# Layer-norm statistics of x taken three batches ahead, the gate bias split joined by DMA, and a reordered end of the scan

## The diff under test

Statistics of x go three batches ahead (`AHEAD`), in a function of their own, `look_ahead`; `step` now makes h, its statistics and their aggregation of one batch in a row. The parts of the gate's bias are no longer mixed on DVE with columns of the identity: three DMAs of one row each put them into `bg_rows`. Each batch of x has its own semaphore. The held gate product of batch 2 is divided, half ahead of the scan's first seed and half behind it. In the scan GpSimd does two pieces less, which come later. The verdict's matmul goes ahead of the last gate product; on DVE one bn_stats goes ahead of the verdict's copy, and z of batch 0 ahead of x1 of batch 1.

```diff
         bg_rest = sb("bg_rest", [3, 2, P])
-        bg_mix = sb("bg_mix", [3, P])
         bg_rows = sb("bg_rows", [3, P], BF16)
...
         in_small = sem("in_small")
-        in_x = [sem(f"in_x{k}") for k in range(B // 2)]
+        in_x = [sem(f"in_x{b}") for b in range(B)]
         in_affine = sem("in_affine")
...
         ga_rep_mm = sem("ga_rep_mm")
+        bg_split = sem("bg_split")
         bg_done = sem("bg_done")
...
         N_SETUP_CONST = 11
-        N_X = 4
+        N_X = 2
+        AHEAD = 3
         LOW, GONE = -3.0e38, 3.0e38
...
         RES_FULL = 2
-        RES_IN_SCAN = RES_FULL + 2 * (B - RES_FULL) - 1
+        RES_IN_SCAN = RES_FULL + 2 * (B - 1 - RES_FULL)
+        RES_ALL = RES_IN_SCAN + 2
         Y0_B = (3, 6, 5)
...
             for b in range(B):
-                sp.dma_start(x_all[0:HALF, b, :, :], x_halves[b, 0]).then_inc(in_x[b // 2], 16)
+                sp.dma_start(x_all[0:HALF, b, :, :], x_halves[b, 0]).then_inc(in_x[b], 16)
             sp.dma_start(gb_col[:, 0:1], ln_gamma.unsqueeze(1)).then_inc(in_affine, 16)
...
             sp.dma_start(route_bias_sb[:, :], route_bias.unsqueeze(0).broadcast_to([P, E_T])).then_inc(in_late, 16)
+            sp.wait_ge(bg_split, 1)
+            for part in range(3):
+                sp.dma_start(bg_rows[part:part + 1, :], bg_part[part:part + 1, part, :]).then_inc(bg_done, 16)
             for e2 in range(2):
...
                     if n == 0 and g == 0:
-                        sp.wait_ge(res_done, RES_IN_SCAN + 1)
+                        sp.wait_ge(res_done, RES_ALL)
                         for k in range(EARLY, FIRST):
...
                 for half in range(2):
-                    step += 1
-                    pool.wait_ge(step_in, min(step, SWEEP_STEPS))
-                    residual(b, 256 * half, 256)
-                for half in range(2):
                     if b == B - 1 and half == 1:
                         break
                     step += 1
-                    pool.wait_ge(step_in, min(step, SWEEP_STEPS))
+                    pool.wait_ge(step_in, step)
+                    residual(b, 256 * half, 256)
+                for half in range(2):
+                    if b == B - 1:
+                        break
+                    step += 1
+                    pool.wait_ge(step_in, step)
                     residual_add(b, 256 * half, 256)
 
 
             def prepare_x1(n):
 
                 if n == B - 1:
-                    pool.wait_ge(res_done, RES_IN_SCAN + 1)
+                    pool.wait_ge(res_done, RES_ALL)
                 pool.wait_ge(v_done, n + 1)
...
             prepare_rstd(0)
+            pool.wait_ge(z_done, 1)
+            residual(B - 1, 256, 256)
+            residual_add(B - 1, 0, 256)
             prepare_lo(0, 0)
...
             for b in range(2):
-                act.dma_start(x_all[HALF:P, b, :, :], x_halves[b, 1]).then_inc(in_x[0], 16)
+                act.dma_start(x_all[HALF:P, b, :, :], x_halves[b, 1]).then_inc(in_x[b], 16)
             act.wait_ge(pool_const, 1)
             a.activation(warm[:, 0:1], minus_half[:, 0:1], ACT.Silu)
             act.wait_ge(in_cond, 16)
             a.activation(c_silu[:, :], c_row[:, :], ACT.Silu).then_inc(c_silu_done, 1)
             a.activation(warm[:, 1:2], minus_half[:, 0:1], ACT.Sigmoid)
             for b in range(2, B):
-                act.dma_start(x_all[HALF:P, b, :, :], x_halves[b, 1]).then_inc(in_x[b // 2], 16)
+                act.dma_start(x_all[HALF:P, b, :, :], x_halves[b, 1]).then_inc(in_x[b], 16)
 
...
             v.tensor_copy(c_silu_t[:, :], bank[:, SETUP_B, 0:B]).then_inc(ct_done, 1)
-            dve.wait_ge(pool_const, N_SETUP_CONST)
+            def step(b, par):
+
+                dve.wait_ge(z1_done, b + 1)
+                v.scalar_tensor_tensor(out=h_all[:, b, :, :], in0=row(R_CA1, b), scalar=1.0, in1=h_all[:, b, :, :],
+                                       op0=ALU.add, op1=ALU.mult).then_inc(h_chain, 1)
+                dve.wait_ge(h_chain, b + 1)
+                v.tensor_tensor(h_all[:, b, :, :], h_all[:, b, :, :], row(R_SA, b), ALU.add).then_inc(h_done, 1)
+                dve.wait_ge(h_done, b + 1)
+                spread(lambda j: h_all[:, b, j, :], stats2[:, par], spread2)
+                dve.wait_ge(spread2, b + 1)
+                wait(dve, shape2, b - 1)
+                moments(1, par, stats2, moments2)
+
+            def look_ahead(b, par):
+
+                dve.wait_ge(in_x[b], 16 * N_X)
+                spread(lambda j: x_all[:, b, j, :], stats1[:, par], spread1)
+                dve.wait_ge(spread1, b + 1)
+                wait(dve, shape1, b - 1)
+                moments(0, par, stats1, moments1)
+
             chain(v.tensor_tensor(bg_rest[:, 0, :], bg3[:, :], bg_part[:, 0, :], ALU.subtract))
             chain(v.tensor_copy(bg_part[:, 1, :], bg_rest[:, 0, :]))
             chain(v.tensor_tensor(bg_rest[:, 1, :], bg_rest[:, 0, :], bg_part[:, 1, :], ALU.subtract))
-            v.tensor_copy(bg_part[:, 2, :], bg_rest[:, 1, :])
-            chain(v.tensor_scalar_mul(bg_mix[:, :], bg_part[:, 0, :], ident[0:3, 0:1]))
-            chain(v.scalar_tensor_tensor(out=bg_mix[:, :], in0=bg_part[:, 1, :], scalar=ident[0:3, 1:2], in1=bg_mix[:, :],
-                                         op0=ALU.mult, op1=ALU.add))
-            v.scalar_tensor_tensor(out=bg_rows[:, :], in0=bg_part[:, 2, :], scalar=ident[0:3, 2:3], in1=bg_mix[:, :],
-                                   op0=ALU.mult, op1=ALU.add).then_inc(bg_done, 1)
-            dve.wait_ge(in_x[0], 16 * N_X)
-            spread(lambda j: x_all[:, 0, j, :], stats1[:, 0], spread1)
-            dve.wait_ge(spread1, 1)
-            moments(0, 0, stats1, moments1)
-            spread(lambda j: x_all[:, 1, j, :], stats1[:, 1], spread1)
-            dve.wait_ge(spread1, 2)
-            moments(0, 1, stats1, moments1)
-
+            v.tensor_copy(bg_part[:, 2, :], bg_rest[:, 1, :]).then_inc(bg_split, 1)
+            for b in range(AHEAD):
+                look_ahead(b, b % 2)
             dve.wait_ge(mod_mm, 1)
...
                           .broadcast_to([P, GROUPS, BG, 2 * S])).then_inc(ga_done, 1)
-
-
-            def scale(b, par, has_last):
-
-                if has_last:
-                    dve.wait_ge(spread2, b)
-                dve.wait_ge(z1_done, b + 1)
-                v.scalar_tensor_tensor(out=h_all[:, b, :, :], in0=row(R_CA1, b), scalar=1.0, in1=h_all[:, b, :, :],
-                                       op0=ALU.add, op1=ALU.mult).then_inc(h_chain, 1)
-                if has_last:
-                    moments(1, 1 - par, stats2, moments2)
-
-            def shift(b, par, has_ahead):
-
-                if has_ahead:
-                    dve.wait_ge(spread1, b + 3)
-                dve.wait_ge(h_chain, b + 1)
-                v.tensor_tensor(h_all[:, b, :, :], h_all[:, b, :, :], row(R_SA, b), ALU.add).then_inc(h_done, 1)
-                if has_ahead:
-                    moments(0, par, stats1, moments1)
-
-            def spread_h(b, par):
-                dve.wait_ge(h_done, b + 1)
-                spread(lambda j: h_all[:, b, j, :], stats2[:, par], spread2)
-
-            def step(b, par, has_last, has_ahead):
-                scale(b, par, has_last)
-                if has_ahead:
-                    dve.wait_ge(in_x[(b + 2) // 2], 16 * N_X)
-                    spread(lambda j: x_all[:, b + 2, j, :], stats1[:, par], spread1)
-                shift(b, par, has_ahead)
-                spread_h(b, par)
-
             dve.wait_ge(rows_act, 2)
-            step(0, 0, False, True)
-            step(1, 1, True, True)
-            dve.wait_ge(rows_act, 4)
-            for i in range(0, (B - 4) // 2):
-                step(i * 2 + 2, 0, True, True)
-                step(i * 2 + 3, 1, True, True)
-            step(B - 2, 0, True, False)
-            step(B - 1, 1, True, False)
-            dve.wait_ge(spread2, B)
-            dve.wait_ge(rstd2_done, B - 2)
-            moments(1, 1, stats2, moments2)
-
+            for b in range(B):
+                if b == 2:
+                    dve.wait_ge(rows_act, 4)
+                step(b, b % 2)
+                if b + AHEAD < B:
+                    look_ahead(b + AHEAD, (b + AHEAD) % 2)
 
...
             first_v(slice(2, 4), Y0_B[-1]).then_inc(v_done, 1)
+            dve.wait_ge(x1_part, 2)
+            first_stats(slice(1, 2))
             dve.wait_ge(verdict_mm, 1)
             v.tensor_copy(again[:, :], bank[0:1, SCAN[0], 0:1]).then_inc(verdict, 1)
             dve.wait_ge(v_done, 1)
             first_x1(slice(2, 4)).then_inc(x1_done, 1)
-            dve.wait_ge(x1_part, 2)
-            first_stats(slice(1, 2))
             dve.wait_ge(x1_done, 1)
...
                 dve.wait_ge(x1_done, n + 1)
-                wait(dve, stats3_done, n)
                 for j in range(NT):
...
             prepare_v(1)
-            dve.wait_ge(res_done, RES_IN_SCAN)
-            dve.wait_ge(v_done, 2)
```

(28 more changed lines are left out.)

## The program it belongs to

```python
# x: 8 batches x 512 tokens x 128
mod = (silu(c) @ wmod).reshape(8, 6, 1, 128)          # sa, ca, ga, sb, cb, gb
h  = layernorm(x) * (1 + ca) + sa
# scan block on h
xn = layernorm(h) * ln_gamma + ln_beta
delta = sigmoid(xn @ w_delta + b_delta); B_t = xn @ w_in + b_in
gate  = sigmoid(xn @ w_gate + b_gate)
h_t = tanh((h_(t-1) * delta_t) @ A + B_t)             # 512 steps
attn = (hs @ C) * gate + h
x = x + ga * attn
# expert block: 32 routed experts and 8 zero experts, top 6
h = layernorm(x) * (1 + cb) + sb
x = x + gb * ffn(h)
```

## Where the time went without the edit

| what | value |
|---|---|
| profiled execution, its own time | 385.85 us |
| its span | 384.1 us |
| busy PE, DVE, ACT, POOL | 364.5, 283.1, 247.1, 250.8 us |
| chain that ended last: PE, ACT, DVE, issue, POOL | 82%, 5%, 3%, 2%, 1% |
| DVE busy of each 4 us, 12 to 32 us | 3.93, 3.87, 3.92, 3.90, 3.93 |
| ACT busy of each 4 us, 24 to 36 us | 4.00, 4.00, 4.00 |
| x by ACT's queue, 128 KB each, from issue to landing | 4.8 us |

### Its profile

How to read it: one execution, slowest core, us unless ns; L and a number is a source line. 1 busy time by engine, 2 the same in 40 slices (tenths; PEclk the granted TensorE clock), 3 DMA queues, 4 the chain that set the end, 5 groups by cost and what they waited for, 6 DMA issues and landing times.

```text
span 384.1 us, 6177 instructions
## 1 busy us (share of the span) xinstructions
PE 364.5 (95%) x1754; PEld 285.4 (74%) x1754; DVE 283.1 (74%) x770; ACT 247.1 (64%) x469; POOL 250.8 (65%) x287
## 2 busy tenths in 40 slices
PE   8369999989999999999999999999999999999995
PEld 5244587766868878878888888888878887888883
DVE  5898467466799669676966895598669866967663
ACT  4799766456947675857686577647575757655551
POOL 4687866537968666765766586568656856666562
PEclk9859999999999999999999999999999999999999
DMA  7792000000786951892399039914971695189401
GB/s 224 150 191 42 1 2 0 2 2 14 201 177 156 211 107 34 203 213 51 68 222 208 18 85 222 181 28 106 216 152 29 162 210 102 34 198 212 85 0 30
DMA packets 27627, 43.70 MB, mean 114 GB/s; under 512 B 2813, under 2 KB 8128, under 8 KB 27592
## 3 DMA queue, kind: packets, MB, share of 16 engines
q1 hardware_dynamic: 26856, 42.10, 52.2%
q10 hardware_dynamic: 736, 1.18, 1.0%
HBM read 40.64 MB, written 2.64 MB: 113 GB/s over the span
## 4 chain that ended last, share of the span: by engine, by line
PE 82%; ACT 5%; DVE 3%; issue 2%; POOL 1%; POOLq 0%; DVEq 0%; ACTq 0%
PE bank L1524 23%; PE bank L1526 22%; PE bank L1525 22%; ACT xn_all L662 2%; PE bank L1459 2%; PE bank L1508 2%; PE bank L1407 2%; ACT h_all L654 2%; PE bank L1429 1%; PE bank L1435 1%; PE bank L1412 1%; PE bank L1520 1%; PE bank L1365 1%; PE bank L1544 1%; PE bank L1500 1%
## 5 line engine op out<-in xcount | busy, mean ns | idle before, releaser
L590 POOL TENSOR_TENSOR act_lo<-gu_raw,act_hi 128x512 fp32r<-128x512 f32 x127 | 164.7, 1304 | 89.6 <-ACT act_hi L774 82.4
L1179 DVE TENSOR_TENSOR bank<-gu_raw,bank 128x512 f32<-128x512 f32 x125 | 86.2, 691 | 62.5 <-ACT gu_raw L781 34.8
L774 ACT ACTIVATE act_hi<-gu_raw 128x512 fp32r<-128x512 f32 x128 | 80.4, 628 | 55.2 <-DVE gu_raw L1200 45.3
L781 ACT ACTIVATE gu_raw<-bank 128x512 f32<-128x512 f32 x128 | 75.2, 588 | 45.4 <-PE bank L1526 45.2
L1524 PE MATMUL bank<-h_hi,w_hi 128*128 128x512 f32 x254 | 103.6, 408 | 0.7 <-DVE gu_raw L1200 0.6
L1526 PE MATMUL bank<-h_hi,w_lo 128*128 128x512 f32 x254 | 100.7, 396 | 0.0
L1525 PE MATMUL bank<-h_lo,w_hi 128*128 128x512 f32 x254 | 100.5, 396 | 0.0
L1524 PEld LDWEIGHTS bank<-h_hi,w_hi 128*128 128x128 f32 x254 | 47.9, 188 | 13.2 <-DVE gu_raw L1200 1.6
L1526 PEld LDWEIGHTS bank<-h_hi,w_lo 128*128 128x128 f32 x254 | 47.8, 188 | 11.4
L1525 PEld LDWEIGHTS bank<-h_lo,w_hi 128*128 128x128 f32 x254 | 47.8, 188 | 9.8
L1524 PE MATMUL bank<-act_hi,w_hi 128*128 128x512 f32 x128 | 51.1, 399 | 0.1
(11 more groups left out here) (197 smaller groups left out, 510.1 us busy)
## 6 DMA issues: line engine op xcount, KB each, us to landing
scan_in<-kept_w SPq DMA_DIRECT2D x16, 512.0 KB, 13.1
route_own<-kept_w SPq DMA_DIRECT2D x16, 512.0 KB, 14.0
x_all<-kept_w SPq DMA_DIRECT2D x14, 512.0 KB, 6.0
rows_room<-kept_w SPq DMA_DIRECT2D x14, 512.0 KB, 9.8
gu_raw<-_L_ffn_gate_up_proj_dram SPq DMA_DIRECT2D x4, 512.0 KB, 9.6
rows_room<-kept_w SPq DMA_DIRECT2D x8, 256.0 KB, 7.5
out_dram<-dn_raw SPq DMA_DIRECT2D x15, 128.0 KB, 2.3
x_all<-in_L_attn_x_dram ACTq DMA_DIRECT2D x8, 128.0 KB, 4.8
```

Source lines behind the costliest of these rows:

```text
L590: g.tensor_tensor(act_lo[:, p % 4, :], act4[:, p % 4, :], act_hi[:, p % 4, :].bitcast(F32), ALU.subtract).then_inc(lo_done, 1)
L774: a.activation(act_hi[:, slot, :], act4[:, slot, :], ACT.Identity).then_inc(hi_done, 1)
L781: a.activation(silu_g[:, q % 3, :], bank[:, GATE_B[p % 2], :], ACT.Silu).then_inc(silu_done, 1)
L1179: v.tensor_tensor(bank[:, UP_B[p % 4], :], silu_g[:, q % 3, :], bank[:, UP_B[p % 4], :], ALU.mult).then_inc(gated_done, 1)
```

## On the chip

The kernel needs nearly the same time, 0.3% less.

| | kernel before | kernel after |
|---|---|---|
| median | 385.87 us (20 executions, 384.65 to 386.88) | 384.52 us (20 executions, 383.06 to 386.20) |
| its profiled execution, span | 385.85 us, 384.1 us | 384.54 us, 382.7 us |
| mean granted clock of TensorE | 0.982 | 0.985 |

The ratio after to before is 0.997, with a 95% interval from 0.9957 to 0.9983: faster by 0.3%, about 1.35 us, where 382.7 us had been forecast; the measured time lies above the stated range of 381.2 to 384.3. The kernel before, timed again beside the new one, came out at 385.87 us where three executions had given 385.24.

The account below looks back on a forecast made before the run. The first 86 us were taken as a chain of dependent work, the expert loop behind as held by PE. Savings of 1.0 + 0.3 + 0.4 + 0.35 + 0.5 = 2.55 us gave 382.7 us, range 381.2 to 384.3.

Parts of the forecast that it names:

- verdict's product moved ahead: Behind the scan: the verdict's matmul can go at 77.4 instead of 78.02, saving 0.35 us.
- front, up to the last batch's scaling: Before the scan: DVE freed of mixing, statistics closed at once, 1.28 us wait gone, less longer batches; about 1.0 us saved.
- start of the scan: Half of 1.09 us of held product leaves the path to the first seed, second sigmoid holds first tanh: 0.3 us.
- end of the scan, the shorter DVE operation: DVE operation at 74.89 takes 0.71 us beside GpSimd, a like one 0.28; GpSimd done two steps sooner: 0.4 us.
- z ahead of x1 of batch 1: Behind the verdict: x1 (0.69 us) follows z, GpSimd operation at 81.71 no longer stretched; z 0.5 us earlier still.
- The longer pace: In the front: chained operations overlap less, about 3.8 us a batch instead of 3.55, taking back part of the gain.
- The GpSimd pieces moved behind z: Behind the scan: GpSimd's moved residual pieces may delay h_lo a little; no size given in the main sum.
- That savings ahead of the experts reach the end nearly whole: Expert loop, held by PE and untouched: what the stages ahead save should reach the end nearly whole.
- The forecast's slower case: Longer DVE chain (2 us), third batch's wait, moved GpSimd pieces (1 us) outrun savings: 387.3 us; slower by over 0.5%: 0.05.

## Review

### Why the prediction was wrong in size and right in direction

The kernel became 1.35 us faster (385.87 to 384.52 us, ratio 0.997, interval 0.9957 to 0.9983), where 2.55 us had been summed and 382.7 us forecast. The forecast stood 1.82 us too low. Of that, 0.63 us is the starting point (three executions of the kernel before gave 385.24 us, twenty gave 385.87), 0.85 us are terms of the sum that did not come, and 0.35 us lies between the lead of 1.70 us that the traces show where the sum ended and the 1.35 of the medians (0.25 of it is gone by GpSimd's last operation of the expert loop in the traces; the rest is not traced).

The gain has two causes, about equal in the traces: 0.82 us of lead come from the front, and 0.84 us from behind the scan (0.46 from the verdict's product moved ahead, 0.38 from z moved ahead of x1 of batch 1). The step that failed worst is the end of the scan, put at 0.4 us and worth nothing.

In the front, DVE starts the first statistics at 6.13 us instead of 6.85, because two edits act together: the bias rows are put together by DMAs, which frees DVE from mixing operations, and each batch of x has its own semaphore, so that the first statistics wait for one batch. With these two edits alone the kernel took 384.97 us against 385.78 (ratio 0.9977, 0.996 to 0.9995). With the DMAs but a semaphore shared by two batches, DVE waited 1.05 us for x, started the statistics at 6.98 us, and the kernel took 385.69 us against 385.80 (ratio 1.0006, 0.9989 to 1.0022). With the whole change but the mixing kept on DVE, semaphores for each batch included, it started them at 6.80 us: neither edit moves the start by itself. Behind the front, the changed start and end of the scan and the new place of z, without any edit in front, brought the first product of h_lo (the small remainder of the experts' input) 0.98 us forward in the trace (86.75 to 85.77), and took 385.28 us against 385.78, where the interval (ratio 0.9976 to 1.0004) still holds no difference.

| step | forecast, us | lead gained in the traces, us |
|---|---|---|
| front, up to the last batch's scaling | 1.0 | 0.82 (41.65 to 40.83) |
| start of the scan | 0.3 | 0.04 |
| end of the scan, the shorter DVE operation | 0.4 | 0.0 |
| verdict's product moved ahead | 0.35 | 0.46 (lead 0.86 to 1.32 at y1, the output's first products behind it) |
| z ahead of x1 of batch 1 | 0.5 | 0.38 (h_lo at 85.43 or 85.05) |
| sum | 2.55 | 1.70 |

- **Front, 1.0 us.** Near in size (0.82), and its pace was right (3.8 us a batch forecast, 3.81 measured, against 3.55 before). The earlier start had been put on freed DVE time alone; the semaphore for each batch, on which it hangs, had not been named. That closing each batch's statistics at once, with three batches ahead, gains something held only with the mixing kept: then the last batch came 0.28 us earlier (41.37). With the DMAs and the semaphores for each batch already there, it cost 0.17 us (40.66 to 40.83). The longer pace, forecast to take back part of the gain, is real: at the sixth batch the new front is 0.98 us behind the old (30.32 against 29.34), and it gains that back over the last two batches. The slower pace had been put on DVE's chained operations; in the trace DVE and GpSimd are both without a wait there, and every second one of GpSimd's small operations `nm` takes 0.64 us instead of 0.20 beside a DVE operation with two inputs (last section). Which of the two engines sets the 3.81 us no run separates.
- **Start of the scan, 0.3 us: failed.** The held products were halved and PE's first seed did go at 45.82. But the second seed (46.60) waits for the second sigmoid, which ends at 46.55, and transposes stand behind it until 47.52; DVE's first h_in (a scan step's input) starts only at 47.18, though the tanh before it ended at 46.71, beside a GpSimd operation that runs to 47.28. From the last scaling to the first step's product it takes 6.70 us instead of 6.74.
- **End of the scan, 0.4 us from a shorter DVE operation: failed, and the largest miss of the sum.** The chain of waits of the kernel before had led through a DVE operation of 0.71 us at 74.89. It fell to 0.29 us as forecast, and a scan step took 1.18 us before and after (74.71 to 75.89, 73.84 to 75.02). Another path was as long: the tanh ended at 75.52, and DVE's h_in started at 75.55 for it, whatever the operation beside it did. An operation shown on the chain of waits was taken for the only thing that the step waits for. In the timeline of the kernel before:

```profile
74.89 0.71 DVE L979 TENSOR_TENSOR x_all<-dn_raw,h_all 128x128 f32<-128x128 f32 x1
75.24 0.28 ACT L719 ACTIVATE H<-bank 128x128 f32<-128x128 f32 x1 [0.63 <-PE bank L1459]
...
75.55 0.29 DVE L1001 TENSOR_TENSOR h_in<-H,scan_in 128x128 f32<-128x128 f32 x1
```

- **Verdict's product ahead of the last gate product, 0.35 us: held,** with 0.46 us measured.
- **z ahead of x1, 0.5 us: held in mechanism, smaller in size.** DVE's 0.69 us is off the path to z, and GpSimd's small operation ahead of z takes 0.20 us instead of 0.65. With x1 put back ahead of z that operation took 0.70 us, z came 0.44 us later and the first h_lo product 0.38 us. The GpSimd pieces moved behind z, named as a possible delay, lie on the chain that ended last. In the chain of the kernel after (start, duration, what):

```profile
80.90 0.86 DVE x_all L1230 x3
...
81.83 1.12 POOL h_all L528
...
83.01 0.61 POOL h_all L534
...
83.70 1.30 POOL h_lo L588
```

  They cost about 0.06 us: the lead falls over them from 1.76 us at z to 1.70 at h_lo, and h_hi, the other input of h_lo, ended at 83.57, 0.13 us ahead of h_lo's start, where h_lo started 0.08 us behind it in the kernel before (85.33, 85.41).
- **That savings ahead of the experts reach the end nearly whole: mostly.** The lead is 1.70 us at h_lo, still 1.72 near 358 us, and 1.45 at the end of GpSimd's last act_lo (the remainder of the experts' activations). A pause of 0.34 us between GpSimd's last two act_lo appears in all four kernels with the reordered end of the scan and in none of the other four. The kernel before with four extra waits in GpSimd's stream had no such pause; its cause is open.
- **The forecast's slower case, 387.3 us.** Its terms (2 us for the chain, 1 us for the pieces, less 1 us) on 385.24 give 387.2. The chain did grow, but the growth was recovered over the last two batches, and the pieces cost 0.06 us.
- **Why a sum of trace instants is hard to see in the times.** Executions of one kernel tend to lie in steps about 1.1 us apart: the kernel before had, in one set of 13, five between 384.65 and 384.82 us and eight between 385.67 and 386.09. The lowest values of before and after (384.65 and 383.06) are 1.6 us apart, the medians 1.35. Two events of such a size are in the traces (last section): an order of two operations near 105.7 us, and a lost clock near 80 us. The kernel before with four waits more, which had neither, took 384.69 us; with the whole change but the mixing on DVE, an execution that had both took 386.28, where most took about 384.84. That they are the steps is likely, not shown. The two profiled executions that the leads are read from, before and after, are alike in both: the longer order, and the full clock.

### What to carry to other kernels

An operation on the chain of waits is worth its time only down to the next input of what follows: before pricing it, look in the timeline for when the other inputs of that instruction are ready. Where work is taken off an engine ahead of a load, look at when the load arrives and what its wait counts: the work may have been free, and a semaphore for each piece may be what turns the freed time into an earlier start. For changes under 1% take the starting point from more executions than three, and follow the lead through the same instants of both traces.

### What was not expected of the hardware

**Two operations ready within ten nanoseconds, and 1.14 us between their two orders.** Near 105.7 us a small DVE operation with two inputs in SBUF and GpSimd's act_lo become ready together. Timelines of all engines, 105 to 107.5 us, of the kernel before, and of the one with four waits more on GpSimd:

```profile
105.75 1.29 POOL L590 TENSOR_TENSOR act_lo<-gu_raw,act_hi 128x512 fp32r<-128x512 f32 x1 [0.21 <-ACT act_hi L774]
105.76 1.46 DVE L1119 TENSOR_TENSOR biased<-score,route_bias_sb 128x160 f32<-128x160 f32 x1
```

```profile
105.73 0.33 DVE L1123 TENSOR_TENSOR biased<-score,route_bias_sb 128x160 f32<-128x160 f32 x1
105.74 1.46 POOL L590 TENSOR_TENSOR act_lo<-gu_raw,act_hi 128x512 fp32r<-128x512 f32 x1 [0.23 <-ACT act_hi L778]
```

In these two traces whichever starts first keeps its own time. With GpSimd first, the DVE operation takes 1.46 us instead of 0.33, and the stretch of the expert loop from 98.6 to 113.3 us (from the router's products to the transposes of the weights) takes 14.70 us instead of 13.56. It took about 14.70 in the profiled executions of the kernel before, the kernel after, the whole change with the mixing kept, the reordered scan alone and the whole change with x1 of batch 1 back ahead of z, and about 13.56 in those of the two that only put the bias together by DMAs (with a semaphore for each batch, or one for two) and of the one with the extra waits. The Trainium skill, "SBUF — State Buffer", section "Who interferes with whom", says it so: "Issue order, not op shape, decides who blocks." By that rule the one that starts second waits for the whole of the first; this trace agrees in the main, as the DVE operation ends at 107.22, 0.18 us behind act_lo's end at 107.04 (0.33 us is what it takes undisturbed), and in the other order GpSimd takes 0.17 us more.

**The same overlap stretches very small operations.** In the kernel after, on GpSimd, 26 to 47 us:

```profile
35.60 0.73 POOL L497 TENSOR_TENSOR mr<-nm,rs 128x4 f32<-128x4 f32 x1
...
38.24 0.20 POOL L497 TENSOR_TENSOR mr<-nm,rs 128x4 f32<-128x4 f32 x1
```

The first starts beside a DVE operation of 0.66 us at 35.61 with two inputs in SBUF and takes 0.73 us; the second has none beside it and takes 0.20. GpSimd's record starts 0.01 us ahead here and it is still the one that is stretched, so recorded starts this close do not tell by themselves who comes first. In the front of the kernel after this happens in each batch to another small operation, `nm`:

```profile
27.19 0.71 DVE L889 TENSOR_TENSOR h_all<-h_all,rows_room 128x512 f32<-128x512 f32 x1
27.32 0.64 POOL L493 TENSOR_TENSOR nm<-mv,minus_one 128x4 f32<-128x4 f32 x1
...
29.46 0.20 POOL L493 TENSOR_TENSOR nm<-mv,minus_one 128x4 f32<-128x4 f32 x1
```

From 9 to 42 us the 15 operations `nm` took 6.54 us instead of 3.03, most of the 4 us more of GpSimd.

**In some executions the clock falls behind PE's pause at the verdict.** Busy time by engine in stretches of 2 us (length, then PE, PEld, DVE, ACT, POOL with their counts, granted clock, DMA share, GB/s), first of the whole change with the mixing kept on DVE, then of the change itself:

```profile
78.00:80.00 2.00, 1.42 (x8) 1.37 (x8) 0.88 (x7) 1.86 (x3) 0.56 (x3) 0.71 0.00 0
80.00:82.00 2.00, 2.00 (x11) 2.00 (x11) 1.28 (x4) 0.01 (x1) 1.02 (x2) 0.50 0.00 0
```

```profile
78.00:80.00 2.00, 1.85 (x16) 1.88 (x17) 0.97 (x6) 1.49 (x2) 1.06 (x3) 1.00 0.00 0
80.00:82.00 2.00, 1.89 (x15) 1.29 (x14) 1.55 (x6) 1.37 (x3) 0.69 (x3) 1.00 0.00 0
```

At 0.50, the 1.2 GHz level, PE gets 11 products done where it otherwise does 15. From y1 to h_lo it took 8.28 us with the mixing kept and 6.90 with the change itself. With the bias put together by DMAs and a semaphore for each batch the clock was 0.50 there too, and the stretch took 8.28 us instead of the 7.28 of the kernel before; with a semaphore for two batches it was 0.50 as well. The length of PE's pause ahead of y1 does not decide it: it was 0.59, 1.27 and 1.33 us in these three executions that lost the clock, and 1.26, 0.59, 0.59, 0.64 and 1.26 us in the five that kept it. What decides it stays open.
